# Two batches gathered in a row, and the broadcast of row numbers in four transfers

**Profiler page.** The page is one execution under the profiler, slowest core; times in us unless marked ns, Lnnn a source line. Parts: engine busy times, 40 slices in busy tenths (PEclk is TensorE's granted clock), DMA queues, the critical chain, the costliest instruction groups (busy, mean ns, idle before and its releaser), DMA issues. The chain is left out here.

```text
span 7561.0 us, 202627 instructions
## 1 busy us (share of the span) xinstructions
PE 5349.8 (71%) x75735; PEld 3901.7 (52%) x75735; DVE 3668.6 (49%) x9138; ACT 2828.9 (37%) x3960; POOL 2969.6 (39%) x3969
## 2 busy tenths in 40 slices
PE   1444444598956999899975655555565679989998
PEld 0222222466644666566655555555555556666666
DVE  4666666656566555555542222222222255555555
ACT  0000000466646677666630000000000067767666
POOL 3999999300011000100017777777777710000000
PEclk9666666799978999899976655566666689999999
DMA  3000000222213333232222222222222233333332
GB/s 45 6 6 6 6 6 6 72 107 98 107 62 109 115 122 115 96 106 103 102 63 52 55 54 54 53 54 53 54 54 54 52 103 121 116 115 119 110 112 93
DMA packets 410065, 555.05 MB, mean 73 GB/s; under 512 B 289377, under 2 KB 292641, under 8 KB 409334
## 3 DMA queue, kind: packets, MB, share of 16 engines
q1 hardware_dynamic: 282692, 475.10, 19.3%
q0 software_dynamic: 53600, 54.86, 3.8%
q10 hardware_dynamic: 73042, 14.13, 0.9%
HBM read 520.42 MB, written 17.33 MB: 71 GB/s over the span
## 5 line engine op out<-in xcount | busy, mean ns | idle before, releaser
L1652 ACT CAST room<-c_ps_rows 128x768 bf16<-128x768 f32 (+1 forms) x3080 | 2458.7, 800 | 1215.4 <-PE c_ps_rows L1680 1056.6
L1680 PE MATMUL c_ps_rows<-yw_nm,room 128*32 128x192 bf16 (+1 forms) x49000 | 1646.7, 256 | 401.3 <-DVE room L1560 300.1
L1008 POOL DMA_INDIRECT bench<-table_pre,idx x1661 | 1623.4, 977 | 597.6 <-issue 492.9
L1702 PE MATMUL c_ps_sum<-room 128*128 128x192 bf16 (+1 forms) x12250 | 1818.0, 267 | 30.1 <-ACT room L1652 13.9
L1702 PEld LDWEIGHTS c_ps_sum<-room 128*128 128x128 bf16 x12250 | 1208.1, 150 | 570.1 <-ACT room L1652 413.1
L1680 PEld LDWEIGHTS c_ps_rows<-yw_nm,room 128*32 128x32 bf16 x49000 | 913.2, 98 | 797.9 <-issue 416.0
L906 PE MATMUL ps_attr<-mats,yw_nm 64*128 64x64 f32 x3328 | 409.9, 421 | 899.3 <-DVE yw_nm L914 890.9
L1563 DVE TENSOR_TENSOR room<-bench 128x3584 bf16<-128x3584 bf16 x490 | 990.9, 2022 | 0.0
L906 PEld LDWEIGHTS ps_attr<-mats,yw_nm 64*128 64x128 f32 x3328 | 376.9, 323 | 963.8 <-issue 963.8
L914 DVE TENSOR_TENSOR yw_nm<-ps_attr,bench 128x512 f32<-128x512 f32 x208 | 143.7, 691 | 1495.1 <-DMA bench<-table_pre,idx 1495.1
L1072 ACT ACTIVATE yw_nm<-yw_nm 128x512 f32<-128x512 f32 x208 | 130.9, 630 | 1850.9 <-DVE yw_nm L914 1850.9
(11 more groups left out here) (300 smaller groups left out, 4723.5 us busy)
## 6 DMA issues: line engine op xcount, KB each, us to landing
room<-cell_src_rows SPq DMA_DIRECT2D x392, 800.0 KB, 4.2
room<-cell_dst_rows SPq DMA_DIRECT2D x98, 800.0 KB, 4.2
yw_nm<-in_attr SPq DMA_DIRECT2D x208, 256.0 KB, 2.9
bench<-table_pre,idx POOLq DMA_INDIRECT x1661
yw_nm<-room SPq DMA_DIRECT2D x100, 60.0 KB, 2.3
idx<-in_cols SPq DMA_DIRECT2D x208, 8.0 KB
first<-in_first SPq DMA_DIRECT2D x208, 0.5 KB
table_x<-x_nm SPq DMA_DIRECT2D x14, 224.0 KB, 2.4
```

What stands on the lines that cost most here:

```text
L1008: pool.indirect_dma_start(k.gath[b][:, t, 0:D], None, table[0:NP, :], bass.IndirectOffsetOnAxis(ap=k.idx[b][:, t:t + 1], axis=0)).then_inc ...
L1652: act.copy(got[m % 4][:, 0:BATCH * wide].rearrange("p (a c) -> p a c", a=2), ps_rows[m % 2][:, :].rearrange("p (a c) -> p a c", a=2)[:, :, ...
L1680: mm = pe.matmul(ps_rows[m % 2][c * CELL:(c + 1) * CELL, at:at + wide], hot[d % 2][:, cell * CELL:(cell + 1) * CELL], k.parts3[:, cell, 0: ...
L1702: mm = pe.matmul(out, pick[d % 2][:, :, 1 + SPILLS + q], got[m % 4][:, s * wide:(s + 1) * wide], start=False, stop=q == QUADS - 1)
```

**Old kernel.**

| | before |
|---|---|
| time, median of 3 runs (lowest to highest) | 7579.96 us (7572.73 to 7582.77) |
| the profiled execution: time, span | 7562.88 us, 7561.0 us |
| TensorE busy; VectorE; ScalarE; GpSimd | 71%; 49%; 37%; 39% |
| gather matmuls (L1680), 49,000 | 1646.7 us busy |
| sum matmuls (L1702), 12,250 | 1818.0 us busy |
| casts (L1652), 3,080 | 2458.7 us busy, 800 ns each |
| comparison for `hot` (L1560), 490 | 517.5 us busy, 1056 ns each |
| comparison for `pick` (L1563), 490 | 990.9 us busy, 2022 ns each |
| transfers on the queues of SyncE and ScalarE with row numbers among them | 19.3% of 16 DMA engines |

**Reference program.**

```python
edge_index = jnp.stack([src, dst])        # 212,500 edges, sorted by dst; 12,500 nodes, 64 features
x = _layernorm(x + _L0_gnn_ref(x, ..., src, dst))          # mean over neighbours, linear, batch norm
x = _layernorm(x + _L1_gnn_ref(x, edge_index, ...))        # two SAGE convolutions
x = _layernorm(x + _L2_gnn_ref(x, edge_attr_64, ..., edge_index))   # an MLP on every edge
x = _layernorm(x + _L3_gnn_ref(x, src, dst, L3_gnn_W))     # mean by dst and mean by src
...
def _mean_aggregate(feat, senders, receivers, num_nodes):
    summed = jax.ops.segment_sum(feat[senders], receivers, num_segments=num_nodes)
    deg = jax.ops.segment_sum(jnp.ones((senders.shape[0],), feat.dtype), receivers, num_segments=num_nodes)
    return summed / jnp.maximum(deg, 1.0)[:, None]
```

**Modification.** TensorE's loop takes two batches in a step: it gathers both, then sums the two batches that the step before gathered, then does the two batches' shares of the node arithmetic. The number of buffers is unchanged. A block's broadcast of row numbers is split into four transfers of a quarter of the columns each; piece p is issued when its buffer is free and when 1 + p batches past the end of block d - 3 have been gathered. VectorE waits for all four.

```diff
@@ -44,6 +44,8 @@
 SPAN = 20
 SPILLS = 2
 ROW = BLOCKS * CELL
+PIECES = 4
+PIECE = ROW // PIECES
 PARTS = 3 * D
 PITCH = PARTS + 2
 OPS = 1 + SPILLS + QUADS
@@ -1484,8 +1486,12 @@
                 b, n = d % 2, i * PAIR + d
                 after(sp, hot_ready, n - 1)
                 sp.sem_inc(go)
-                row = cells[bass.ds(n, 1), :] if not isinstance(n, int) else cells[n:n + 1, :]
-                sp.dma_start(rows16[b], row.to_broadcast([P, ROW])).then_inc(rows_in[b], 16)
+                for p in range(PIECES):
+                    after(sp, gathered, i * BODY_BATCHES + batch_of(d - 3) + 2 + p)
+                    sp.sem_inc(go)
+                    part = slice(p * PIECE, (p + 1) * PIECE)
+                    row = cells[bass.ds(n, 1), part] if not isinstance(n, int) else cells[n:n + 1, part]
+                    sp.dma_start(rows16[b][:, part], row.to_broadcast([P, PIECE])).then_inc(rows_in[b], 16)
 
             for d in range(PAIR):
                 load(0, d)
@@ -1555,7 +1561,7 @@
 
             def sel(i, d):
                 b, n = d % 2, i * PAIR + d
-                dve.wait_ge(rows_in[b], i * (16 * CT) + 16 * (d // 2 + 1))
+                dve.wait_ge(rows_in[b], PIECES * (i * (16 * CT) + 16 * (d // 2 + 1)))
                 after(dve, gathered, i * BODY_BATCHES + batch_of(d - 2) + 1)
                 dve.tensor_scalar(hot[b], rows16[b], k.lane1[:, 0:1], None, ALU.is_equal).then_inc(hot_ready, 1)
                 after(dve, segmented, i * BODY_BATCHES + batch_of(d - 2) + 1)
@@ -1684,7 +1690,7 @@
 
             def segment(i, m):
                 n = i * BODY_BATCHES + m
-                quads = quads_of(m) if m >= 0 else [(d - PAIR, q) for d, q in quads_of(BODY_BATCHES - 1)]
+                quads = quads_of(m) if m >= 0 else [(d - PAIR, q) for d, q in quads_of(BODY_BATCHES + m)]
                 pe.wait_ge(copied, n + 1)
                 pe.wait_ge(pick_ready, i * PAIR + quads[-1][0] + 1)
                 for s, (d, q) in enumerate(quads):
@@ -1704,16 +1710,20 @@
                 mm.then_inc(segmented, 1)
 
             def body(i, first=False):
-                for m in range(BODY_BATCHES):
+                for m in range(0, BODY_BATCHES, 2):
                     gather(i, m)
+                    gather(i, m + 1)
                     if m > 0 or not first:
+                        segment(i, m - 2)
                         segment(i, m - 1)
                     if m >= CHUNK_BATCHES or not first:
-                        work.tensor(pe, 2 * i + m // CHUNK_BATCHES - 1, m % CHUNK_BATCHES, both_rows, summed)
+                        for at in (m, m + 1):
+                            work.tensor(pe, 2 * i + at // CHUNK_BATCHES - 1, at % CHUNK_BATCHES, both_rows, summed)
 
             body(0, True)
             with pe.Fori(1, NCH // 2) as i:
                 body(i)
+            segment(NCH // 2, -2)
             segment(NCH // 2, -1)
             for m in range(CHUNK_BATCHES):
                 work.tensor(pe, NCH - 1, m, both_rows, summed)
```

**Estimate beforehand.** The prediction took ScalarE's casts to bound each pair of batches in the passes over cells. It summed 7580 - 185 (fewer changes) + 80 (later sums) = 7475 us, with 7390 to 7570 in 8 cases of 10.

**After the run.** The edit saved 2.7% of the run time.

The kernel takes 7375.23 us (median of 4 runs, 7368.15 to 7378.41) where the kernel before took 7576.34 us on the same chip: a ratio of 0.9734, 95% interval 0.9717 to 0.9751. The profiled execution took 7378.41 us, its span is 7376.4 us.

The account below looks back on a forecast made before the run.

Parts of the forecast that it names:

- a gain of 185 us from fewer changes: Five passes over cells: pairing batches halves TensorE's changes between matmul kinds, saving 0.12 us for each of 1540 pairs.
- a loss of 80 us from later sums: Sums lag one more batch, so VectorE's total and comparison come later and TensorE waits longer for the comparison: 80 us.
- The reading that most of the gap is a cost of the change: Ahead of TensorE's sums: loads start 0.16 us later even where nothing is waited for, so mostly a matmul-switching cost.
- that ScalarE would bound a pair at 1.79 us: Passes over cells: a pair's loads take TensorE less than two casts, so ScalarE bounds, 1.79 us with gaps between casts.
- The estimate by TensorE's loads: TensorE's time for a pair, from two gathers' loads, two sums' loads and two gaps: 1.65 us.
- Nothing for the broadcast: Broadcast of row numbers, 4.2 us to land: pieces begin later, the last still over two batches before the comparison; counted nothing.
- The strongest way to the other side: TensorE waits some 0.6 us for nearly every one of 490 blocks, 300 us against 185: 7690 us; slower overall 0.17.

**Why the prediction was right and wrong.**

The way was right: 7475 us was forecast, 7375 was measured, just below the range of 7390 to 7570. Both terms of the sum, a gain of 185 us from fewer changes and a loss of 80 us from later sums, had the right sign and were too small, the gain by more. That the sum came within 100 us is in part luck, as the two errors work against each other.

**The main cause.** With two batches gathered and then two summed, TensorE goes half as often from one kind of matmul to the other. With the pairs alone, the broadcast put back to one transfer, the kernel took 0.9721 of the time before, as much less as with the whole change (0.9734). With gathers and sums in turn, but each sum a batch later so that none lacks its cast, it took 0.9950, and the 0.16 us gap ahead of the sums stayed. The reading that most of the gap is a cost of the change, not a wait for the cast, held. In a stretch where TensorE's clock is at its lower level (granted clock 0.50) the gap is 0.30 us, as a cost of TensorE's own would be and a wait for ScalarE need not. Not all of the gain is of that kind: in the fourth pass over cells, which has no node arithmetic on TensorE, the time fell from 617.0 us (four transfers, batches in turn) by 28.5 us with the later sum and by another 48.5 with the pairs.

**The step that failed: that ScalarE would bound a pair at 1.79 us, so that a pair saves only 0.12 us and all of them 185.** The prediction took the 1.73 us of two casts for what ScalarE needs. In the old rhythm the second cast of the two was waiting for its gather. In the third pass of the kernel before, that gather's matmuls ran from 3513.06 to 3513.57 us:

```profile
3513.06 0.51 PE L1680 MATMUL c_ps_rows<-yw_nm,room 128*32 128x192 bf16 x16
```

The first cast had ended at 3512.70 + 0.80 = 3513.50, and the second began at 3513.63. With both inputs ready, two casts take 1.50 us. The estimate by TensorE's loads, 1.65 us, was the better one: 1.59 and 1.62 us were seen. ScalarE bounds only some pairs: 1.79 us was seen where a gather waits for a cast to free its buffer, which in the fourth pass it did 95 times in 286 pairs, 21.4 us in all. In that pass the change saved 86.8 us, 0.30 us a pair, where 0.12 was taken. Some 14 us of these have no term in the prediction: stops of TensorE ahead of gathers, which the profile puts down to nothing, fell from 34.9 to 20.7 us. At 0.30 us, 1540 pairs would save 467 us instead of 185, as an estimate from this one pass.

**The loss by the later sums: right in kind, too small.** The sums end later against the gathers, so VectorE's total, its node arithmetic and the next comparison come later. 80 us was the estimate. The waits of the gathers' matmuls for the comparison, added up over the five passes from the end of each one's first chunk, rose from 77.7 us in 36 waits to 227.5 in 97, by 150 us. They grew in the first, third and fifth pass above all, those with most work on VectorE, as was forecast; in the first they rose from 57 to 125 us and took the whole gain (716.4 us before, 717.6 after). TensorE's mean granted clock over that pass fell as well, from 0.93 to 0.89. With VectorE's comparison for the next block moved ahead of the total and the node arithmetic, these waits fell to 14.7 us, the clock of the first pass was 0.92, and the kernel went from 0.9734 to 0.9531 of the time before, about 155 us, some 130 of them in the first, third and fifth pass. The 155 us are not the price of the later sums alone: the waits that went had in part been there in the kernel before, and others came in their place. The new order of VectorE without the pairs was not run.

**What stays open.** At the fourth pass's rate all pairs would have given 467 us, and 201 came: of the 266 us between them the longer waits are about 150, and for the rest no run shows a cause. Part of it is that the second pass saves 0.14 us a pair where the fourth saves 0.30, though its gathers wait only about 10 us for the comparison. There the stops ahead of gathers that the profile puts down to nothing rose from 24.9 to 42.1 us, while they fell in the fourth, and the gathers' loads wait 44.3 us for casts, against 21.4 in the fourth. What causes the stops, no run tests.

**Nothing for the broadcast: right.** With the four transfers alone the kernel took 0.9976 of the time before, and beside the pairs they make no difference that can be seen. The strongest way to the other side, 0.6 us of waiting in nearly every one of 490 blocks, came to about half its 300 us: the 227.5 us lie in 97 waits of 2.3 us on average, not in every block, and the gain was larger than the 185 us set against them. (With its own figures that way gives 7695 us, not 7690.)

**What to carry to other kernels.**

Where a loop alternates two kinds of matmul, look at the gap ahead of each change: if it is there when nothing is waited for, gather the work of each kind in longer runs. An engine's time for two instructions, from a stretch in which it waits for another engine, is not its floor; check whether the second could have begun earlier. A longer run delays whatever reads its result: find what stands behind that reader in its engine's order, and move what the next run needs ahead of it, all of it: here the second comparison stayed behind, and the first sums of blocks then waited for that one.

**What was not expected of the hardware.**

Two casts of 128x768 from PSUM take 1.50 us in the kernel after when both inputs are ready, and one takes 0.80: the second ends 0.70 after the first.

A stop can cost TensorE time after it has ended. In the kernel whose VectorE compares for the next block ahead of the total and the node arithmetic, TensorE stood idle for 4.15 us ahead of 1803.09 us, until VectorE's second comparison had ended at 1800.83 + 2.03 = 1802.86 us (timeline: start us, us, engine, line, operation [idle before <- releaser]):

```profile
1800.83 2.03 DVE L1573 TENSOR_TENSOR room<-bench 128x3584 bf16<-128x3584 bf16 x1
...
1803.09 0.14 PEld L1710 LDWEIGHTS c_ps_sum<-yw_nm,room 128*128 128x128 bf16 x1 [4.15 <-issue]
...
1804.38 1.11 PEld L1692 LDWEIGHTS c_ps_rows<-yw_nm,room 128*32 128x32 bf16 x32 [0.29 <-issue]
...
1805.79 1.15 PEld L1714 LDWEIGHTS c_ps_sum<-room 128*128 128x128 bf16 x8 [0.30 <-issue]
...
1807.24 0.96 PEld L1692 LDWEIGHTS c_ps_rows<-yw_nm,room 128*32 128x32 bf16 x32 [0.29 <-issue]
...
1811.22 0.62 PEld L1692 LDWEIGHTS c_ps_rows<-yw_nm,room 128*32 128x32 bf16 x32
```

Its granted clock (the column behind POOL's busy time) was 1.00 from 1796 to 1799 us, ahead of the stop. In three stretches behind it:

```profile
1803.00:1806.00 3.00, 2.90 (x41) 2.29 (x42) 2.87 (x7) 0.73 (x2) 0.00 (x0) 0.50 0.00 0
1806.00:1808.00 2.00, 2.00 (x28) 1.70 (x30) 0.60 (x1) 0.78 (x2) 0.00 (x0) 0.50 0.50 107
1809.00:1812.00 3.00, 3.00 (x79) 2.25 (x76) 1.40 (x5) 2.35 (x4) 0.00 (x0) 1.00 0.15 50
```

After the stop the clock is at its lower level, 1.2 GHz, a pair takes 1807.24 - 1804.38 = 2.86 us, and the gap ahead of the sums is 0.30 us; from 1809 on it is at 2.4 GHz, and the same 32 loads take 0.62 us instead of 1.11.
